# Attention values from 32 columns of V in two halves, projections cut into pieces, and the first queries' transfers on ScalarE

**Profiler page.** The page is one execution under the profiler, slowest core; times in us unless marked ns, Lnnn a source line. Parts: engine busy times, 40 slices in busy tenths (PEclk is TensorE's granted clock), DMA queues, the critical chain, the costliest instruction groups (busy, mean ns, idle before and its releaser), DMA issues.

```text
span 1834.4 us, 21369 instructions
## 1 busy us (share of the span) xinstructions
PE 1611.1 (88%) x8390; PEld 607.6 (33%) x8390; DVE 1221.9 (67%) x1438; ACT 1032.7 (56%) x1978; POOL 63.9 (3%) x55
## 2 busy tenths in 40 slices
PE   4777499999999999998999999998898968888899
PEld 1333233233333333333333333332222223332333
DVE  4788855557888888888887887884101046782533
ACT  1110255546777777777776776775655425367433
POOL 7000400000000000000000000000000000000000
PEclk7555555557999999999998998997656558799999
DMA  5120410000002300002300000000004007100000
GB/s 187 52 92 15 69 25 0 1 0 7 1 1 40 39 1 7 1 1 37 42 1 6 1 1 19 1 1 1 1 0 78 0 10 118 44 1 1 1 1 12
DMA packets 25090, 41.98 MB, mean 23 GB/s; under 512 B 4382, under 2 KB 16646, under 8 KB 24350
## 3 DMA queue, kind: packets, MB, share of 16 engines
q1 hardware_dynamic: 24990, 40.62, 11.2%
HBM read 30.90 MB, written 9.70 MB: 22 GB/s over the span
## 4 chain that ended last, share of the span: by engine, by line
PE 70%; DVE 13%; ACT 13%; issue 3%; DMA 0%; ACTq 0%; SPq 0%; DVEq 0%
PE ps L1081 25%; PE ps L1062 25%; ACT PR L606 11%; DVE PM L891 6%; PE ps L1382 3%; PE ps L1351 3%; PE ps L1051 2%; DVE C L998 2%; PE ps L1308 2%; PE ps L1340 2%; DVE C L780 1%; PE ps L1327 1%; PE ps L1182 1%; PE ps L1163 1%; PE ps L1235 1%
## 5 line engine op out<-in xcount | busy, mean ns | idle before, releaser
L606 ACT ACTIVATE PR<-ps 128x512 f32<-128x512 f32 (+2 forms) x1792 | 909.8, 590 | 445.7 <-PE ps L1062 388.4
L891 DVE TENSOR_REDUCE PM<-ps 128x2 f32<-128x1024 f32 (+1 forms) x832 | 944.4, 1180 | 224.4 <-PE ps L1051 221.9
L1051 PE MATMUL ps<-KS,QU 35*128 35x512 f32 (+1 forms) x1664 | 656.5, 528 | 69.4 <-DVE PM L891 61.1
L1062 PE MATMUL ps<-QU,KS 35*128 35x512 f32 x1600 | 652.6, 514 | 72.3 <-ACT PR L606 71.3
L1062 PEld LDWEIGHTS ps<-QU,KS 35*128 35x128 f32 x1600 | 294.6, 214 | 662.7 <-ACT PR L606 469.9
L1081 PE MATMUL ps<-PR,V 128*9 128x512 f32 x3200 | 509.2, 711 | 0.0
L1051 PEld LDWEIGHTS ps<-KS,QU 35*128 35x128 f32 x1664 | 285.8, 216 | 145.9 <-DVE PM L891 99.7
L998 DVE TENSOR_REDUCE C<-ps 128x1 f32<-128x128 f32 (+7 forms) x128 | 91.7, 752 | 31.7 <-PE ps L1310 30.4
L791 DVE RECIPROCAL RD<-ps 128x16 f32<-128x16 f32 x16 | 4.1, 253 | 158.9 <-PE ps L1112 158.8
L721 ACT ACTIVATE PR<-ps,b1c 128x512 f32<-128x512 f32 x64 | 43.9, 687 | 82.5 <-PE ps L1351 82.5
L1081 PEld LDWEIGHTS ps<-PR,V 128*9 128x9 f32 x3200 | 50.4, 90 | 113.1 <-ACT PR L606 89.4
(11 more groups left out here) (153 smaller groups left out, 613.0 us busy)
## 6 DMA issues: line engine op xcount, KB each, us to landing
KS<-kparts SPq DMA_DIRECT2D x24, 400.2 KB
kparts<-K SPq DMA_DIRECT2D x12, 512.0 KB, 3.2
ctxT<-in_ctxT SPq DMA_DIRECT2D x12, 256.0 KB, 5.6
KS<-kparts SPq DMA_DIRECT2D x96, 32.0 KB
flat<-q2parts SPq DMA_DIRECT2D x18, 128.0 KB
flat<-k2parts SPq DMA_DIRECT2D x18, 128.0 KB
QU<-qparts SPq DMA_DIRECT2D x64, 32.0 KB
flat<-in_fc1T SPq DMA_DIRECT2D x1, 2048.0 KB
```

Of the source, the lines that this page charges most:

```text
L606: act.activation(dst, src, ACT.Exp).then_inc(S["exp_done"], 1)
L891: dve.tensor_reduce(PM[:, 2 * t:2 * t + 2, qb, i], ps[:, bank:bank + 2, 0:cwidth(i)], AX.X, ALU.max)\
L1051: return pe.matmul(ps[:, 2 * (n % 2) + r, 0:cwidth(i)], QU[row, u % 3, t, qb * P:(qb + 1) * P], keys[g % 2][row, t, i * CW:i * CW + cwidth ...
L1062: pe.matmul(ps[:, score_bank(n), :], keys[(u // NHALF) % 2][row, t, kt * P:(kt + 1) * P], QU[row, u % 3, t, :], start=True, stop=True, til ...
```

**Starting point.**

- Time, median of 3 runs: 1827.9 us (1826.6 to 1832.69)
- Profiled execution: 1836.41 us, its span 1834.4 us
- Mean granted TensorE clock: 0.807 of full
- TensorE busy: 1611.1 us, 88% of the span
- VectorE busy: 1221.9 us, 67%
- ScalarE busy: 1032.7 us, 56%
- GpSimd busy: 63.9 us, 3%

**Task.**

```python
# x: (1, 1024, 128), ctx: (1, 6404, 128), fp32; 16 heads of 8
qp = layernorm(x) @ Wq + bq                 # 1024 queries
kp, vp = ctx @ Wk + bk, ctx @ Wv + bv       # 6404 keys and values
attn = softmax(einsum('bhqd,bhkd->bhqk', qh, kh) / sqrt(8))
out = einsum('bhqk,bhkd->bqhd', attn, vh)
x = x + out @ Wo + bo
# then, on x: layernorm, causal self attention over 1024 rows (16 heads of 8),
# layernorm, a mixture of 8 experts (top 2) of 128 -> 512 -> 128, residuals
```

**Change tried.**

- Every values matmul of both attentions takes 32 columns of V in place of 9: the head's own 9 and the 23 that follow them in memory (a pad of 32 zeros stands behind V). All 32 output rows of a head are written; the extra ones are not used, and the zeroing of the accumulator before the first unit goes.
- In the cross attention the values of one step come as two passes over the four heads, 256 queries each, one behind the other, in the place of one pass of 512. The number of these matmuls doubles.
- A key projection of 512 keys is cut into two matmuls of 256 and a value projection's four matmuls are set between different slots of the first unit. VectorE's second part of keys and queries (`kl`, `ql`) becomes an item of its own, some slots later.
- The store and the loads of the first unit's queries are issued by ScalarE in place of SyncE, and ScalarE runs one square root on a dummy at the very start.

Its core, with the unchanged helpers left out:

```diff
@@ -77,18 +77,23 @@
 def order1():
 
 
-    items = [("ln", 0), ("nx", 0), ("k", 0), ("xt", 0), ("k", 1), ("q", 0), ("k", 2), ("k", 3)]
-    halves = {1: ("ln", 1), 2: ("nx", 1), 3: ("xt", 1), 4: ("q", 1)}
+    key_pieces = lambda c: [("kp", c, 0), ("kp", c, 1), ("k", c)]
+    items = [("ln", 0), ("nx", 0)] + key_pieces(0) + [("xt", 0), ("kl", 0)] + key_pieces(1) + [("q", 0), ("ql", 0)]
+    items += [("kl", 1)] + key_pieces(2) + [("kl", 2)] + key_pieces(3) + [("kl", 3)]
+    halves = {1: ("ln", 1), 2: ("nx", 1), 3: ("xt", 1), 4: ("q", 1), 5: ("ql", 1)}
     slot = lambda u, i, x: [(w, u, i) + divmod(x, PAIRS) for w in ("hi", "lo")]
     for c in range(CHUNKS):
+        tiles = min(4, KT - 4 * c)
         for x in range(QB * PAIRS):
             items += slot(0, c, x)
-            if x == 1 and c + 4 < CHUNKS:
-                items.append(("k", c + 4))
-            if x == 3 and c in halves:
+            if c + 4 < CHUNKS:
+                items += {0: key_pieces(c + 4)[:1], 1: key_pieces(c + 4)[1:], 4: [("kl", c + 4)]}.get(x, [])
+            if x >= 2 and x - 2 < tiles:
+                items.append(("vp", c, x - 2))
+            if x == 1 + tiles:
+                items.append(("v", c))
+            if x == 6 and c in halves:
                 items.append(halves[c])
-            if x == 5:
-                items.append(("v", c))
     items += [("parts", 0), ("vt", 0)]
     side = [(u, i, x) for u in range(1, UNITS) for i in range(CHUNKS) for x in range(QB * PAIRS)]
     held = []
...
@@ -112,12 +117,13 @@
     for u in range(UNITS):
         for kt in range(KT):
             a, b = take(1), take(1)
+            before = ("values",) + ((u, kt - 1) if kt else (u - 1, KT - 1))
             items += [("score", u, kt, 0)] + a[:1] + [("score", u, kt, 1)] + a[1:]
             items += [("score", u, kt, 2)] + b[:1] + [("score", u, kt, 3)] + b[1:]
             items += held
             held.clear()
             if kt or u:
-                items.append(("values", u, kt - 1) if kt else ("values", u - 1, KT - 1))
+                items += [before + (0,), before + (1,)]
             if u and kt == 0:
                 items.append(("end", u - 1))
             if kt == 0:
...
@@ -139,7 +145,8 @@
 maxima_use = lambda u: USE1["rows", u]
 output_use = lambda u: USE1["out", u]
 
-PROJ = [x for x in ITEMS1 if x[0] in ("k", "v", "vt", "nx", "xt")]
+PROJ = [({"kp": "k", "vp": "v"}.get(x[0], x[0]), x[1]) for x in ITEMS1
+        if x[0] in ("vt", "nx", "xt") or x[0] in ("kp", "vp") and x[2] == 0]
 PROJ_USE = {x: n for n, x in enumerate(PROJ)}
 score_bank = lambda n: 4 + n % 3
 proj_bank = lambda x: score_bank(PROJ_USE[x])
...
@@ -323,7 +330,8 @@
         [QU] = shared(("QU", [P, 3, PAIRS, QH], F32R))
         QUf = sb("QUf", [P, 3 * PAIRS * QH * 2], BF16)
         TK = sb("TK", [P, NG, PAIRS, P], F32R)
-        V = sb("V", [P, KT, H, VC])
+        Vf = sb("Vf", [P, KT * H * VC + 32])
+        V = Vf[:, 0:KT * H * VC].rearrange("p (t h c) -> p t h c", t=KT, h=H)
         V2 = V[:, 0:NB, :, :]
         VTAIL = sb("VTAIL", [P, NG, P])
         qf, q3 = shared(("qf", [P, N], F32), ("q3", [P, SPLIT, N], F32R))
...
@@ -415,6 +423,25 @@
             PORTS[0].append((2 * (n % 2), S["p1_ready"], n + 1, S["p1_free"], n + 1))
             c = len(PORTS[1]) + 1
             PORTS[1].append((7, S["post_psum"], c, S["post_read"], c))
+
+        def queries_out(eng, half):
+
+            eng.wait_ge(S["q_l"], half + 1)
+            q = slice(half * QH, (half + 1) * QH)
+            eng.dma_start(qparts[:, :, q].rearrange("j p n -> p j n"), q3[:, :, q].bitcast(F32))\
+               .then_inc(S["q3stored"], 16)
+            eng.wait_ge(S["q3stored"], 16 * (half + 1))
+
+        def queries_in(eng, u):
+
+            g, half = divmod(u, NHALF)
+            for i in range(SPLIT):
+                src = qparts[i, g * HG * HD:(g + 1) * HG * HD, half * QH:(half + 1) * QH]\
+                    .rearrange("(t r d) n -> r d t n", t=PAIRS, d=HD)
+                for j in range(SPLIT):
+                    for r in range(2):
+                        row = 64 * r + (SPLIT * j + i) * HD
+                        eng.dma_start(QU[row:row + HD, u % 3, :, :].bitcast(F32), src[r]).then_inc(qu_in[u % 3], 16)
 
         block = ctx.enter_context(nc.Block())
 
...
@@ -482,27 +498,18 @@
                 sp.wait_ge(kstored[c % KRING], 16 * (c // KRING + 1))
                 stage_keys(0, c * CW, cwidth(c), first_keys[c])
 
-            def store_queries(half):
-
-                sp.wait_ge(S["q_l"], half + 1)
-                q = slice(half * QH, (half + 1) * QH)
-                put(qparts[:, :, q].rearrange("j p n -> p j n"), q3[:, :, q].bitcast(F32), S["q3stored"])
-                sp.wait_ge(S["q3stored"], 16 * (half + 1))
-
             store_keys(0)
             first_stage(0)
-            store_queries(0)
-            stage_queries(0)
             for c in range(1, CHUNKS):
                 store_keys(c)
                 if c >= 2:
                     first_stage(c - 1)
                 if c == 7:
-                    store_queries(1)
-                    stage_queries(1)
-                    stage_queries(2)
+                    queries_out(sp, 1)
+                    queries_in(sp, 1)
+                    queries_in(sp, 2)
             first_stage(CHUNKS - 1)
-            sp.wait_ge(S["ones_set"], 5 + 2 * HG)
+            sp.wait_ge(S["ones_set"], 6 + 2 * HG)
             stage_tail()
 
             sp.wait_ge(S["v_proj"], VG + 1)
...
@@ -605,6 +613,8 @@
                 act.wait_ge(S["s_ready"], n + 1)
                 act.activation(dst, src, ACT.Exp).then_inc(S["exp_done"], 1)
 
+            act.wait_ge(S["warm_set"], 1)
+            act.activation(exp_warm[:, :], exp_warm[:, :], ACT.Sqrt)
             act.wait_ge(S["wkv_in"], 32)
             for item in ITEMS1:
                 what, u = item[:2]
...
@@ -621,6 +631,9 @@
                     q = slice(u * QH, (u + 1) * QH)
                     act.wait_ge(S["q_f32"], u + 1)
                     act.activation(q3[:, 0, q], qf[:, q], ACT.Copy).then_inc(S["q_h"], 1)
+                if what == "ql" and u == 0:
+                    queries_out(act, 0)
+                    queries_in(act, 0)
                 if what == "v":
                     n = min(4, KT - 4 * u)
                     act.wait_ge(S["v_proj"], u + 1)
...
@@ -857,7 +870,7 @@
 
             second = way(1)
 
-            dve.memset(ps[:, ACC, :], 0.0).then_inc(S["acc_zero"], 1)
+            dve.memset(exp_warm[:, :], 1.0).then_inc(S["warm_set"], 1)
             dve.wait_ge(S["wkv_in"], 32)
             for item in ITEMS1:
                 what, u = item[:2]
...
@@ -874,13 +887,15 @@
                     dve.wait_ge(S["q_proj"], u + 1)
                     dve.tensor_scalar(qf[:, q], ps[:, proj_bank(("xt", u)), :], cols[:, 0:1], SCALE,
                                       ALU.add, ALU.mult).then_inc(S["q_f32"], 1)
+                if what == "ql":
+                    q = slice(u * QH, (u + 1) * QH)
                     dve.wait_ge(S["q_h"], u + 1)
                     dve.tensor_tensor(q3[:, 1, q], qf[:, q], q3[:, 0, q].bitcast(F32), ALU.subtract)\
                        .then_inc(S["q_l"], 1)
-                if what == "k":
+                if what == "kl":
                     b, w = u % KRING, cwidth(u)
                     dve.wait_ge(S["k_h"], u + 1)
-                    dve.scalar_tensor_tensor(out=K3[:, b, 1, 0:w], in0=ps[:, proj_bank(item), 0:w], scalar=cols[:, 1:2],
+                    dve.scalar_tensor_tensor(out=K3[:, b, 1, 0:w], in0=ps[:, proj_bank(("k", u)), 0:w], scalar=cols[:, 1:2],
                                              in1=K3[:, b, 0, 0:w].bitcast(F32), op0=ALU.add, op1=ALU.subtract)\
                        .then_inc(S["k_l"], 1)
                 if what == "lo":
...
@@ -1072,16 +1087,20 @@
                                   start=(t == 0), stop=(t == PAIRS - 1))
                 i.then_inc(S["s_ready"], 1)
 
-            def values(u, kt):
-
-                pe.wait_ge(S["exp_done"], SPU * u + (HG if kt == 0 else 1 + HG * (kt + 1)))
-                if kt == 0 and u:
-                    pe.wait_ge(S["acc_copied"], u)
+            def values(u, kt, part):
+
+                a, w = part * QH // 2, QH // 2
+                if part == 0:
+                    pe.wait_ge(S["exp_done"], SPU * u + (HG if kt == 0 else 1 + HG * (kt + 1)))
+                    if kt == 0 and u:
+                        pe.wait_ge(S["acc_copied"], u)
                 for h in range(HG):
-                    i = pe.matmul(ps[32 * h:32 * h + VC, ACC, :], V[:, kt, (u // NHALF) * HG + h, :],
-                                  PR[:, (KT * u + kt) % STEP, h, :], start=(kt == 0), stop=False,
+                    v0 = (kt * H + (u // NHALF) * HG + h) * VC
+                    i = pe.matmul(ps[32 * h:32 * h + 32, ACC, a:a + w], Vf[:, v0:v0 + 32],
```

(53 more changed lines are left out.)

**Forecast.** The prediction took TensorE's clock to bound the kernel where the change acts. 1827.9 - 125 (clock) - 17 (projections) - 1 (queries' transfers) + 12 (matmuls) = 1697 us; it predicted 1695 us, range 1645 to 1780.

**Outcome.** The kernel now needs 3.4% more time.

The changed kernel took 1894.7 us (median of 4 executions, 1879.2 to 1929.8) against 1827.3 us before (1825.8 to 1832.7): ratio 1.0335, 95% interval 1.0233 to 1.0437. It is slower by about 3.4%, and its executions differ by 51 us where those four of the kernel before differ by 7 (36 more of them, further down, lie between 1819.9 and 1844.6 us). Ratios leave out executions more than 1.5% above the fastest of the same kernel (here that of 1929.8 us); where such executions are themselves the effect, they are listed by their times, and those above 1875 us are called long. The profiled one took 1906.1 us, its span is 1904.0 us, its mean granted clock 0.766 where it was 0.807.

The account below looks back on a forecast made before the run.

Parts of the forecast that it names:

- 32 columns will raise the clock: First and last unit: values filling all 128 columns raise the clock soon after values begin; 144 us saved, 125 counted.
- The price of the wider and doubled matmuls: Values groups in every warm step: twice the matmuls and wider weights may add 0.03 us, over 400 steps 12 us.
- The projections and the first queries: First unit's slots: projections in pieces half hidden beside VectorE's maxima, 15 to 20 us; queries' transfers 1 or 2 us.
- The other side that was named: All 400 steps: clock stays low, halves cost 0.1 us each, 40 us, outweighing projections' 17: 1851 us; slower given 0.06.

**Why the prediction was wrong.**

The prediction was 1695 us, from 1645 to 1780; the kernel took 1894.7.

**The main cause of the slowdown** is a late fetch of TensorE's instructions, which stopped TensorE for 1.41 us and cost it the full clock for 171 us. The change takes the values of a step as two passes of 256 queries (the halves) in place of one of 512. That doubles the values matmuls, so TensorE uses up the 256 instructions of a 16 KB packet in 14.7 us in place of 21.2. While the loads of the keys for a later head group ran, with packets of 25 KB, one fetch came 27.6 us behind the last. TensorE stopped in the middle of a values group, and went on 1.8 us after the late packet's end; the granted clock fell to 0.50, the lower level (1.2 GHz), and stayed there until the unit's tail. That unit took 199 us in place of 142, 57 of the 70 us by which the profiled execution was longer. With the halves taken out and the rest of the change kept, the kernel took 1827.8 us against 1827.5 before, and none of 10 executions was long (above 1875 us). With the halves kept and the key loads cut into small packets, one chunk at a time, it took 1833.3 us, again none of 10 long. With one pass in just the first 20 steps of the two units beside which these loads run, it took 1827.1 us, none of 6 long, while the whole change was long in 4 of 6 on the same chip (1889 to 1898 us) and as fast as before in the other two (1822.6 and 1836.1). And a single pause of 3.12 us put into the kernel before at the same place cost 55 us, with 174 us at 0.50. A late fetch by itself does no harm: beside the earlier key loads one came 26.9 us behind the last in the kernel before, 29.8 with the one pass, and 24.1 in the changed kernel, and none of the three stopped TensorE. Late and used up fast have to meet. The Trainium skill, "Runtime: NRT & Kernel Launch", section "Instruction fetch mechanics", says that an engine's instructions are refilled in blocks of 256 through a DMA queue of its own, and that this is mostly hidden. The packets of 16 KB here agree with the blocks; hidden it was not in the two long executions that have a trace. The other six long ones of the changed kernel, 8 of 10 in all, are known only by their times (1879 to 1930 us) and mean clocks (0.750 to 0.782).

**The step that failed: "32 columns will raise the clock."** This was 125 of the 143 us of expected gain. The clock had been seen to rise right behind the tail's matmuls of 128 rows and 128 columns (the tail is the last 4 keys of a head, taken once at a unit's end), and the prediction took it that values filling all 128 columns would do the same. In the changed kernel the clock was 0.50 all through the first unit (TensorE busy for 50.00 of 50 us at 300 us), rose at its tail as before, and was at a mean of 0.53 in the last unit (0.57 before). So values with 128 rows and four times 32 columns, between scores of 35 rows, did not raise the clock. The rise at the tail was read rightly and is there again in unit 4, at 1045 us, but it was one event, and the tail is not the only work that brings a rise. In the kernel before the clock also rose twice inside the last unit, at 1312.2 and 1377.1 us, just behind the start of projections of 128 rows and 128 columns. In the second traced execution of the changed kernel it rose at 1030.0 us, 5.6 us ahead of the tail, behind sixteen short bf16 matmuls, and so it did in the first unit of the kernels with one pass, with small key packets and with the pause (at 412 to 420 us, 4 to 5 us ahead of the tail). The Trainium skill, "TensorE: Matmul & The Clock Gate", section on the HAM clock gate, has the clock go to full speed after a short stretch of sustained busy time; the traces disagree: from 220 to 400 us the changed kernel's TensorE was busy all but 0.2 us, at 0.50. What these kinds of work share that the steps lack was not tried.

**The price of the wider and doubled matmuls.** The prediction said 0.03 us a step of 128 keys, and that was right: a values group takes 1.07 us where it was 1.04 at the full clock, 1.93 where it was 1.89 at 0.50, and a step at 0.50 takes 4.13 in place of 4.09. Over 300 steps at the full clock and 100 at 0.50 this is an estimate of 13 us (300 x 0.03 + 100 x 0.04). It is the columns that cost this: one pass of 512 with 32 columns takes 1.07 us too. What the prediction left out was the supply of instructions, which no busy time shows.

**The projections and the first queries.** Cutting the projections of keys and values into pieces was expected to give 15 to 20 us, issuing the first queries' transfers on ScalarE 1 or 2; together they gave 8.5: the first unit's tail exponential starts at 212.4 us in place of 220.9. The pieces were not hidden. The chain of the changed kernel still goes through two pieces of a key projection, 1.15 us each, where one of 2.02 stood, and through a new wait for key and query transfers:

```profile
92.28 1.15 PE ps L1183 x2
94.16 1.15 PE ps L1183 x2
...
103.74 2.78 DMA qparts<-q
107.18 1.55 SPq L444
116.36 2.45 DMA KS<-kparts
```

SyncE issues the second half's query loads there, one after the other from 106.5 to 113.2 us, ahead of the next chunk's key loads, and TensorE waits 4.2 us for those keys. Against that, the wait of 7.4 us for the first queries, which the kernel before had, is gone. What the transfers on ScalarE gave by themselves was not measured. The gain of 8.5 us and the estimated loss of 13 us nearly cancel, which fits that the kernel without the stop is where it was (1827.8 against 1827.5 us with one pass and 32 columns).

**The other side that was named** (the clock stays low, and the halves cost 0.1 us a step: 1851 us) had the right first half and the wrong mechanism for the loss: the measured price was 0.03 us a step, and the loss came from the stop.

**What stays open.** The halves alone, with 9 columns and the old projections, were long in 2 of 10 executions; the whole change in 8 of 10. The change moves all units some 7 us earlier and so moves the fetches against the key loads, which may decide how late a fetch comes; this is only argued, and the shares of the schedule and of the 32 columns in it were not separated. That the key loads delay the fetch is shown by cutting them up, not by which packet it waited behind. The stop is not the only way to lose the clock: in the kernel before it fell at 977.7 us without one, behind waits of 0.27, 0.40 and 0.50 us within 5 us:

```profile
976.00 0.50 PE L1051 MATMUL ps<-KS,QU 35*128 35x512 f32 x2 [0.40 <-DVE PM L891]
...
977.22 0.45 PE L1092 MATMUL ps<-identb,C 128*3 128x128 bf16 x10 [0.50 <-DVE PM L891]
...
979.48 0.79 PE L1062 MATMUL ps<-QU,KS 35*128 35x512 f32 x1
```

There the tail was 10 us off and the clock was back at 991.4 us, so it cost little. The execution of 1929.8 us (clock 0.750) may have had more than one long low stretch; it has no trace.

**What to carry to other kernels.**

Count instructions as a load of their own: where a change doubles the small matmuls of an engine that runs near its limit, look at the spacing of its instruction packets in the trace and at what large transfers run beside them, and keep those transfers in small packets. Treat the full clock as a state that one short stop can lose, and that the kernel's usual work may not bring back: price the stop by the time to the work behind which the clock rises in the trace (here 57 us for 1.4), not by its length. Before a forecast rests on what raises the clock, list every rise in the trace with the work just ahead of it, and not the first one alone. When executions of a kernel differ by 3% among themselves while those of the kernel before do not, look for an event, and list executions before any median.

**What the runs showed of the hardware.**

- A gap of 1.41 us on TensorE, and one of 1.68, was followed 2.3 us later by a fall of the granted clock from 1.00 to 0.50, and one of 3.12 us at once; one of 0.43 us was not. In the kernel before the clock also fell, at 977.7 us, behind three waits of 0.27, 0.40 and 0.50 us within 5 us.
- At 0.50 TensorE stayed 97 to 100% busy with matmuls of 35 rows by 128 columns and of 128 rows by four times 9 (or 32) columns for 160 to 200 us without the clock rising. It rose right behind the unit's tail of matmuls of 128 rows and 128 columns (431.6 us before), beside projections of that size in the last unit (1312.2 and 1377.1 us before), and, 4 to 6 us ahead of a tail, behind sixteen bf16 matmuls (1030.0 us in the second traced execution of the changed kernel).
- A fetch of 256 instructions of TensorE could be 12 to 13.4 us later than its usual spacing of 14.5 to 15 us while packets of 25 KB, mostly 2.5 to 3.8 us each, were on the DMA engines at a mean share of about 0.5. In the three traces with such a fetch TensorE had a gap and went on 1.8 to 2.0 us after the packet's end. A fetch 9.4 us later than usual (24.1 us) stopped nothing.
- With packets of about 2 KB and a share of 0.22 the largest spacing while the key loads ran was 15.6 us.
